# Middle part of a fused audio-tower kernel: gamma of group 0 in another PSUM bank, three pieces of work in another order

**Profile.** One profiled execution on the slowest core, in us unless ns is written; L12 is line 12 of the kernel. 1 busy time (PEld: TensorE's weight loads), 2 busy tenths in 40 slices (PEclk: granted clock), 3 DMA queues, 4 the chain that ended last, 5 costly groups with the idle time before them and its releaser, 6 DMA issues.

```text
span 163.3 us, 2701 instructions; the slowest of 8 cores (160.6 to 163.3 us)
## 1 busy us (share of the span) xinstructions
PE 140.6 (86%) x1010; PEld 97.2 (60%) x1010; DVE 117.1 (72%) x199; ACT 101.9 (62%) x207; POOL 81.9 (50%) x53
## 2 busy tenths in 40 slices
PE   0426899999989998999959975999899999999992
PEld 0204464444222575888838854688688799999440
DVE  0558877884968998969663999689597486888211
ACT  3435569986666945799929697929497934322100
POOL 8029999999585495999996369600010010000000
PEclk9999999999999999999999999599999999999999
DMA  5997999910025099999473997070534000000011
GB/s 156 231 230 170 161 329 316 307 50 6 0 32 225 0 287 265 297 387 322 183 257 114 283 268 304 4 257 0 193 86 177 0 0 4 4 0 4 0 64 64
DMA packets 5789, 24.64 MB, mean 151 GB/s; under 512 B 784, under 2 KB 912, under 8 KB 4112
## 3 DMA queue, kind: packets, MB, share of 16 engines
q1 hardware_dynamic: 5488, 23.94, 47.2%
q10 hardware_dynamic: 288, 0.52, 1.4%
HBM read 22.36 MB, written 0.52 MB: 140 GB/s over the span
## 4 chain that ended last, share of the span: by engine, by line
PE 49%; POOL 16%; DVE 13%; ACT 9%; DMA 6%; issue 5%; SPq 1%; DVEq 0%; POOLq 0%; ACTq 0%
POOL roped L382 7%; PE proj L1157 6%; PE proj L1156 6%; DMA qk_thrice<-in_qk_thrice 6%; PE act_ring L973 5%; PE proj L957 4%; ACT exps L446 3%; PE tok_den L1093 3%; PE act_ring L1168 3%; PE act_ring L1167 3%; POOL w_lo L373 3%; PE tok_out L983 2%; PE tok_out L1093 2%; PE tok_out L1099 2%; PE tok_den L1099 2%
## 5 line engine op out<-in xcount | busy, mean ns | idle before, releaser
L634 DVE TENSOR_REDUCE tok_den<-proj 128x1 f32<-128x512 f32 x32 | 20.5, 691 | 7.4 <-PE proj L957 7.3
L446 ACT ACTIVATE exps<-act_ring 128x512 f32<-128x512 f32 x32 | 18.5, 597 | 9.5 <-PE act_ring L973 9.0
L957 PE MATMUL proj<-qk_parts 96*128 96x512 f32 x32 | 13.1, 512 | 9.1 <-DVE qk_parts L821 6.3
L707 DVE TENSOR_TENSOR w_lo<-w_raw,w_hi 128x2048 fp32r<-128x2048 f32 x8 | 20.0, 2498 | 0.8 <-ACT w_hi L460 0.8
L1156 PE MATMUL proj<-x_hi,ternary 128*128 128x128 f16 x176 | 20.0, 219 | 0.0
L1157 PE MATMUL proj<-x_lo,ternary 128*128 128x128 f16 x176 | 20.0, 219 | 0.0
L368 POOL TENSOR_TENSOR rstd<-var,minus_half 128x1 f32<-128x1 f32 x4 | 4.8, 1190 | 27.7 <-DVE var L656 27.7
L1156 PEld LDWEIGHTS proj<-x_hi,ternary 128*128 128x128 f16 x176 | 17.3, 98 | 0.3 <-issue 0.3
L1157 PEld LDWEIGHTS proj<-x_lo,ternary 128*128 128x128 f16 x176 | 17.2, 98 | 0.0
L491 ACT ACTIVATE ternary<-ffn_raw 128x1024 f16<-128x1024 f32 (+2 forms) x12 | 16.7, 1397 | 0.0
L973 PE MATMUL act_ring<-qk_parts 98*128 98x512 f32 x32 | 15.5, 512 | 1.1 <-ACT exps L446 0.5
(11 more groups left out here) (142 smaller groups left out, 306.3 us busy)
## 6 DMA issues: line engine op xcount, KB each, us to landing
w_raw<-in_w_attn SPq DMA_DIRECT2D x10, 1024.0 KB, 6.9
ffn_raw<-in_w_ffn SPq DMA_DIRECT2D x3, 1024.0 KB, 10.7
ffn_raw<-in_w_ffn SPq DMA_DIRECT2D x6, 512.0 KB, 13.0
ffn_raw<-in_w_ffn SPq DMA_DIRECT2D x3, 768.0 KB, 12.6
qk_thrice<-in_qk_thrice SPq DMA_DIRECT2D x4, 384.0 KB, 8.5
qk_raw<-in_qk SPq DMA_DIRECT2D x1, 512.0 KB, 5.8
qk_parts<-qk_high SPq DMA_DIRECT2D x2, 256.0 KB, 6.7
qk_parts<-qk_high ACTq DMA_DIRECT2D x2, 256.0 KB, 6.8
```

Source lines behind the costliest of these rows:

```text
L446: nc.scalar.activation(exp_tile(m, i)[:, :], bank[:, :], ACT.Exp, scale=TOK_SCALE).then_inc(ring_read, 1)
L634: ins = nc.vector.reduce_max(row_max[:, m, 2 * half + i:2 * half + i + 1], PB[2 * half + i][:, :], AX.X)
L707: nc.vector.tensor_tensor(w_lo[s][:, :], w_raw[s][:, :], w_hi[s][:, :].bitcast(FP32), ALU.subtract).then_inc(w_split[j], 1)
L957: ins = nc.tensor.matmul(PB[t][:, :], QK[g][0:PARTS, 0, b, t * P:(t + 1) * P], QK[g][0:PARTS, 1, b, :], start=True, stop=True)
```

**Timings so far.**

- time, median of 3 runs: 164.91 us (164.43 to 165.21)
- profiled execution: 165.06 us, span 163.3 us on its slowest core
- TensorE busy: 140.6 us (86%)
- VectorE busy: 117.1 us (72%)
- ScalarE busy: 101.9 us (62%)
- GpSimd busy: 81.9 us (50%)
- chain that ended last: TensorE 49%, GpSimd 16%, VectorE 13%, ScalarE 9%, DMA 6%

**Task.**

```
# x: (64, 96, 512); each core takes 8 entries, in two groups of four
h = tok(x)                     # softmax(q'k) applied to v, per entry: (64, 32, 512)
# attention over 32 rows, 16 query heads, 4 key/value heads of 128
q, k, v = (layernorm(h) @ W.T for W in (Wq, Wk, Wv))
q, k = rope(rms_norm(q, qn_w)), rope(rms_norm(k, kn_w))
att = softmax(mask(q * HD**-0.5 @ k.T))
h = h + (att @ v).reshape(B, T, 2048) @ Wo.T
# ffn with ternary weights, one scale per matrix
gamma = mean(abs(w))           # one number for each of w1, w2, w3
tern(w) = clip(round(w / (gamma + eps)), -1, 1)
y = layernorm(h)
h = h + (sigmoid(y @ tern(w1).T) * (y @ tern(w2).T)) @ tern(w3).T
```

**Modification.** Five orders differ, and one bank. The matrix product for gamma of group 0 (of w1) writes the second bank of ScalarE's ring, as those of w2 and w3 already did, and stands on TensorE behind the second group's scores instead of ahead of the first value projection of group 1. VectorE's low part of chunk 6 stands behind `project(1, 2)`; that of chunk 7 and gamma's inverse stand behind group 0's context; that of chunk 9 behind group 1's `context_tops`; `take_out(0)` behind group 1's context. ScalarE takes the squares of (1, 3) ahead of the high part of chunk 7, and its last absolute sum of w1 and the first of w2 stand elsewhere. TensorE does group 1's high-by-high output product ahead of the last pass of group 0's output.

```
--- before.py
+++ after.py
@@ -84,7 +84,7 @@
 
 def dve_ring():
 
-    entries = [("scores", 0), ("gamma", 0), ("scores", 1), ("out", 0), ("out", 1)]
+    entries = [("scores", 0), ("scores", 1), ("out", 0), ("out", 1)]
     return {e: n for n, e in enumerate(entries)}
 
 
@@ -195,7 +195,7 @@
         ACTB = [bank(f"act_ring{i}") for i in range(ACT_BANKS)]
         OUT, DEN = bank("tok_out"), bank("tok_den")
         V1_BANK, X2_BANK = DEN, [ACTB[0], DEN]
-        DVEB = {("scores", 0): OUT, ("gamma", 0): OUT, ("scores", 1): OUT, ("out", 0): DEN, ("out", 1): OUT}
+        DVEB = {("scores", 0): OUT, ("scores", 1): OUT, ("out", 0): DEN, ("out", 1): OUT}
 
         tok_out, tok_den = [OUT, PB[3]], [DEN, PB[2]]
 
@@ -572,12 +572,11 @@
             square(1, 2)
             take_turned(0, 3)
             take_turned(0, 4)
+            square(1, 3)
             w_high(7)
-            square(1, 3)
             take_turned(1, 0)
             take_turned(1, 1)
             abs_sum(0, 2)
-            abs_sum(0, 3)
             square(1, 4)
             exponentials(0)
             take_turned(1, 2)
@@ -588,9 +587,10 @@
                 context_high(0, b)
             take_v(1)
             take_turned(1, 4)
+            abs_sum(0, 3)
             w_high(9)
+            abs_sum(1, 0)
             first_step(0, 0)
-            abs_sum(1, 0)
             exponentials(1)
             abs_sum(1, 1)
             abs_sum(1, 2)
@@ -712,13 +712,8 @@
                 return DVEB[e]
 
             def invert_gamma(w):
-                if w == 0:
-                    bank = entry("gamma", w)
-                    nc.vector.tensor_reduce(gamma[:, w:w + 1], bank[:, 0:FFN_CHUNKS], AX.X, ALU.add).then_inc(dring_read, 1)
-                    dve.wait_ge(dring_read, dring["gamma", w] + 1)
-                else:
-                    dve.wait_ge(gamma_full, w)
-                    link(nc.vector.tensor_reduce(gamma[:, w:w + 1], ACTB[1][:, 0:FFN_CHUNKS], AX.X, ALU.add))
+                dve.wait_ge(gamma_full, w + 1)
+                link(nc.vector.tensor_reduce(gamma[:, w:w + 1], ACTB[1][:, 0:FFN_CHUNKS], AX.X, ALU.add))
                 link(nc.vector.tensor_scalar(gamma[:, w:w + 1], gamma[:, w:w + 1], 1.0 / (FF * D), GAMMA_EPS, ALU.mult, ALU.add))
                 nc.vector.reciprocal(inv_gamma[:, w:w + 1], gamma[:, w:w + 1]).then_inc(inv_set, 1)
 
@@ -853,25 +848,25 @@
             w_low(5)
             project(1, 1)
             project(0, 4)
+            project(1, 2)
             w_low(6)
-            project(1, 2)
             project(1, 3)
             take_scores(0)
             project(1, 4)
             finish_probs(0)
             add_last_rope()
-            w_low(7)
-            invert_gamma(0)
             context_tops(0)
             for b in range(GB):
                 context_low(0, b)
+            w_low(7)
+            invert_gamma(0)
             take_scores(1)
             finish_probs(1)
+            context_tops(1)
             w_low(9)
-            context_tops(1)
-            take_out(0)
             for b in range(GB):
                 context_low(1, b)
+            take_out(0)
             apply_norm(2, h2[0][:, :], x2n[:, :], x2n_done)
             second_step(0, 0)
             invert_gamma(1)
@@ -1111,14 +1106,10 @@
             def total_gamma(w):
                 pe.wait_ge(abs_summed, FFN_CHUNKS * (w + 1))
                 if w == 0:
-                    bank, done = enter_dve("gamma", w), dring_full
+                    pe.wait_ge(ring_read, len(ring))
                 else:
-
-                    pe.wait_ge(ring_read, len(ring))
-                    if w > 1:
-                        pe.wait_ge(inv_set, w)
-                    bank, done = ACTB[1], gamma_full
-                nc.tensor.matmul(bank[:, 0:FFN_CHUNKS], ones[:, :], fsum[:, w, :], start=True, stop=True).then_inc(done, 1)
+                    pe.wait_ge(inv_set, w)
+                nc.tensor.matmul(ACTB[1][:, 0:FFN_CHUNKS], ones[:, :], fsum[:, w, :], start=True, stop=True).then_inc(gamma_full, 1)
 
             def turn_x2(n):
                 pe.wait_ge(x2n_done, n + 1)
@@ -1224,18 +1215,18 @@
             turn(1, 2)
             project(0, NPROJ - 1)
             turn(1, 3)
-            total_gamma(0)
             project(1, NPROJ - 1)
             turn(1, 4)
             out_high_high(0, range(KD))
             scores(1)
+            total_gamma(0)
             out_high_high(0, range(KD, HEADS))
             out_low_high(0)
             for j in range(NPROJ, NCHUNKS - 1):
                 out_high_low(0, j)
             weigh_values(1)
+            out_high_high(1, range(HEADS))
             out_high_low(0, NCHUNKS - 1)
-            out_high_high(1, range(HEADS))
             total_gamma(1)
             out_low_high(1)
             turn_x2(0)
```

**After the run.** New time over old: 0.9683, so faster.

The kernel after took 159.50 us, the median of 4 runs (159.29 to 160.11), against 165.01 us before: a ratio of 0.9683, 95% interval 0.9653 to 0.9714. It is 5.5 us faster.

What follows compares the result with a forecast made beforehand. TensorE was taken to bound the kernel behind 102 us. 3.0 us gained from two waits less 1.3 us for the new gap left 1.7 us, plus about 0.8 us for the clock: 162.4 us, range 160.8 to 164.5.

Steps and rivals of the forecast that it cites:

- two waits of TensorE: Ahead of 102 us, TensorE's VectorE waits, 1.18 us (probabilities) and 1.91 us (context's high parts), both go: 3.0 us gained.
- new gap: TensorE stands still about 1.4 us between group 1's context and output, where it stood 0.41: 1.3 us lost net.
- the clock: Slow stretch right behind the two waits, worth 1.7 us, may go: somewhat better than even odds, about 0.8 us entered.
- Squares first: ScalarE's squares of (1, 3) ahead of a 1.90 us rounding bring group 0's probabilities about 1.3 us earlier.
- Low part of chunk 7 and gamma off the path: VectorE's 2.28 us and some 0.5 us move behind the context; ScalarE's values copy then probably releases group 0's output product.
- The feared slow stretch behind the new gap: Some risk, no size given, that TensorE's new gap between context and output brings a slow clock stretch of its own.
- The way to slower: Group 0's output ends some 4 us behind the context, delaying the first ffn product; with a slow stretch, 166.3 us.

**Why the prediction was wrong.**

It forecast faster, 162.4 us with a range of 160.8 to 164.5; the kernel took 159.5. The direction was right and the time lies below the range. Its sum had +3.0 for two waits of TensorE, -1.3 for a new gap, and +0.8 for the clock, 2.5 us. The traces give, on the core that sets the end, 1.4 + 1.7 for the waits, -1.1 behind them, 1.5 for the clock, and 1.9 us that the sum did not have: 5.4.

- **The missing term is the main error.** The prediction said that ahead of 102 us TensorE waits twice, both times for VectorE. There was a third wait, 1.72 us at 84.30 us, for GpSimd. The change moves VectorE's low part of chunk 6 behind a projection, and the prediction gave that move nothing. In the kernel before, this low part and GpSimd's addition for the last query block of group 0 ran at the same time; the addition took 3.33 us instead of 1.30, and TensorE stood still for it. The profile before showed it: GpSimd had 16% of the chain that ended last, the addition stood in that chain as the step that released TensorE, and the addition just ahead of it, of the same size, took 1.29 us. The rows that the prediction rests on begin at 85 us. With that low part alone put back into the kernel after, the first ffn product came 1.87 us later (counted, as all such starts here, from TensorE's turn of group 0's rows on the same core); with that move alone made in the kernel before, 1.92 us earlier, and the time fell to 163.55 us, about 1.8 us less. The main cause of the outcome is that TensorE no longer waits for VectorE's and GpSimd's work ahead of group 0's output product (4.9 of the 5.4 us, before what is lost behind it and won by the clock), and the largest single piece of it is this collision.

  The Trainium skill ("SBUF — State Buffer", section "Who interferes with whom") states that a VectorE instruction with two inputs in SBUF and a GpSimd instruction that reads SBUF exclude each other, whichever starts first holding the other up. The trace agrees: the addition began 0.38 us behind the low part and ended 1.15 us behind its end, about the time it needs alone.

- **Squares first: right.** The prediction had ScalarE's squares of (1, 3), ahead of a rounding of 1.9 us, bring the probabilities 1.3 us earlier. With the squares alone put back, group 0's context product, its output product and that of group 1 all came 1.3 to 1.4 us later.

- **Low part of chunk 7 and gamma off the path: right.** The output product was forecast to wait for ScalarE's copy of the values, and it did. With the low part alone put back the first ffn product came 1.17 us later. Together with the squares the two waits were sized at 3.0 us, and measured 3.1.

- **The new gap: about right, and the loss a little oversized.** The change makes TensorE stand still between group 1's context and its output product. That was forecast as 1.4 us and measured 1.54. The loss was put at 1.3 us, though the forecast's own two gaps, 1.4 and 0.41 us, differ by 1.0. From group 0's output product to the first ffn product the kernel after needs 27.39 us against 26.33, 1.1 more. Some 0.25 of it is gamma's product, which moved behind this point. With the old order of group 1 put back (TensorE's pass and VectorE's low part of chunk 9) the first ffn product came only 0.5 us earlier, since the pass then waited 0.67 us for that low part; the time, 159.70 us, did not differ measurably.

- **The clock: the gain was forecast, its size and its reason only in part.** The kernel before had a slow stretch right behind the wait for the context: four output products took up to 1.9 us instead of 1.2, at a granted clock of 0.54 through the stretch. The prediction put its worth at 1.7 us and, on somewhat better than even odds that it would go, entered 0.8. It was gone on all 32 cores, and the traces give 1.5 us, so 0.7 us of the miss lies here. It counts in full although only 44% of the cores had it before (81 of 184): the slowest of eight cores sets the end, and in 21 of 23 executions that core was one of them. The prediction named both waits as the reason. The runs leave one: with the squares and the low part of chunk 7 put back, and so waits of 1.39 and 1.44 us, no core of 24 had the fall; with the wait for the context alone lengthened to 2.0 us, 15 of 32 had it. The feared slow stretch behind the new gap of 1.54 us did not come on any of 32 cores.

- **The way to slower did not happen.** The feared chain was that group 0's later output delays its normalisation, the ternary weights and the first ffn product. It had room: the first ffn product follows the last output pass directly, as before.

Each put back alone, the pieces add up: 1.87 (low part of chunk 6) + 1.36 (squares) + 1.17 (low part of chunk 7) - 0.51 (order of group 1) = 3.89 us, against 3.88 between cores at full clock. Little is left in that sum for the move of gamma's product and inverse, which was not put back alone. Its part is in the clock: the inverse ahead of the context made that wait 1.91 us, where the low part of chunk 7 alone made it 1.45, and three short VectorE operations in its place, with a wait of 2.01 us, brought the fall back.

**What to carry to other kernels.**

Where the chain passes through an engine's small operation, compare it with its equals: an addition that takes 3.33 us where most of its kind take 1.3 is being held up, and a neighbour that runs beside it is the first suspect. Then look who waits for it. Two more of GpSimd's nine additions of this kind took 3.3 and 3.4 us, in both kernels, beside earlier low parts on VectorE, but TensorE did not wait there; moving the neighbour was worth 1.9 us only where it did. Look for waits in the whole stretch that a change touches, not only where the order of work looks tightest. A loss that only some cores have counts in full when the slowest core sets the time, so read the clock of every core and count them.

**What the runs showed of the hardware.**

The holding up goes both ways. In the kernel after, VectorE's addition of the mask started while one of GpSimd's additions ran, and took 1.27 us; the same instruction for the other group, with GpSimd idle, took 0.69. Its timeline:

```profile
86.56 1.29 POOL L382 TENSOR_TENSOR roped<-rope_cos,rope_sin 128x512 f32<-128x512 f32 x1 [0.25 <-DVE rope_sin L684]
...
87.13 1.27 DVE L738 TENSOR_TENSOR scores_sb<-scores_sb,mask 128x512 f32<-128x512 f32 x1
...
94.88 4.59 POOL L373 TENSOR_TENSOR w_lo<-w_raw,w_hi 128x2048 fp32r<-128x2048 f32 x1
...
102.75 0.69 DVE L738 TENSOR_TENSOR scores_sb<-scores_sb,mask 128x512 f32<-128x512 f32 x1
```

GpSimd's low part of chunk 8 shows it once more: 4.59 us here, and 6.59 us in the kernel before, where VectorE's low part of chunk 7 had begun 0.11 us ahead of it. These 2.0 us and the 2.0 us of the addition for the last query block are nearly all of the 4.1 us that GpSimd's busy time lost.

Waits of TensorE of 1.9 to 2.0 us ahead of group 0's output product, with the engine otherwise busy around them, were followed by the lower clock on 42 to 56% of the cores: 81 of 184 in the kernel before, 18 of 32 with chunk 6's low part moved there alone, 30 of 72 and 15 of 32 with the wait lengthened by three short operations. Waits of 1.44 to 1.54 us were followed by it on none of the cores of four kernels, and the 1.70 us wait for the held-up addition, earlier in the same part, on none of the eight cores of the one execution with chunk 6's low part put back. On which cores it falls changed from execution to execution. The Trainium skill ("TensorE: Matmul & The Clock Gate", Part 1) describes a gate with two levels that follows how busy the engine has lately been; the granted clock of 0.53 to 0.54 in the slow stretches, with full clock behind them, agrees.
